# A decoder layer with experts: mixer, routing and row scatter re-staged, with residual sums moved to TensorE

## What was changed

The five-stage division of the first part is redrawn, and the order inside a step is new on all engines; there are 12 steps and not 13, all written out.

- The convolution and the keys go from stage 1 to stage 0 on VectorE, and other stages likewise one down.
- The weight of the first head norm is folded into a second centring matrix CW; TensorE makes the centred and weighted `mem` with it after ScalarE has read the first centring. VectorE multiplies by `r2`, adds the bias row and multiplies by `qn`. The two products `qw` and `qb` on GpSimd are gone.
- TensorE adds the residual X2 into PSUM with an identity matmul; VectorE reads the statistics from PSUM; ScalarE copies the sum back to X2 after them.
- The ranks are made from the four one-hots directly; the tile `sel` is gone, and `selg` is reduced from 128x256.
- There are two payload tiles (PAY0 in the upper part of WGU), two sets of `place` and two semaphores. Five experts and not seven lie outside the shared part; the last part of the weights is loaded in two pieces.
- The loads of `x` for group 1 and of the context for group 1 are issued earlier.

```diff
-ELOW = 7
+ELOW = 5
...
-            if not (isinstance(g, int) and g == 0):
-                engine.wait_ge(scattered, landed(g - 1))
+            if g >= 2:
+                engine.wait_ge(scattered[g % 2], landed(g // 2 - 1))
...
-        bt, gam, og, qw, qb = (high(G * C) for _ in range(5))
+        bt, gam, og = (high(G * C) for _ in range(3))
...
+        PART4 = taken[0]
+        PAY0 = high(G * TOPK * ROW).rearrange("p (q r) -> p q r", r=ROW)
...
-            sp.dma_start(WGU[:, PART3:], w_gu[:, PART3:]).then_inc(high_in, 16)
+            sp.dma_start(WGU[:, PART3:PART4], w_gu[:, PART3:PART4]).then_inc(high_in, 16)
+            sp.wait_ge(scattered[0], landed(NG // 2 - 1))
+            sp.dma_start(WGU[:, PART4:], w_gu[:, PART4:]).then_inc(high_in, 16)
...
# GpSimd
-                    nc.gpsimd.tensor_tensor(as_tok(qw), as_tok(qn), ROWS[:, 0:1, :].to_broadcast([P, G, C]),
-                                            ALU.mult).then_inc(qw_ready.sem, 1)
...
-                    nc.gpsimd.tensor_tensor(as_tok(qb), as_tok(qn), ROWS[:, 1:2, :].to_broadcast([P, G, C]),
-                                            ALU.mult).then_inc(qb_ready.sem, 1)
...
# TensorE
+            def plus_x2(dst, g, b):
+
+                return nc.tensor.matmul(as_tok(dst)[:, b, :], ident, X2[:, G * g + b, :], start=False, stop=True)
...
+                    gated.done(pe, i - 3)
...
+                            nc.tensor.matmul(as_tok(pM)[:, b, :], as_chan(yo)[:, k, b * T:(b + 1) * T], WO[:, k, :],
+                                             start=(k == 0), stop=False)
+                        last = plus_x2(pM, i - 3, b)
...
+                    memsq.done(pe, i - 2)
...
+                            last = nc.tensor.matmul(as_tok(pM)[:, b, c * P:(c + 1) * P], as_chan(mem)[:, c, b * T:(b + 1) * T],
+                                                    CW[:, c, :], start=True, stop=True)
+                    last.then_inc(mw_mm.sem, 1)
...
+                        nc.tensor.matmul(bank, TRI[:, 1, :], cum[:, :], start=True, stop=False)
+                        for k in range(TOPK):
+                            for e_ in range(b):
+                                nc.tensor.matmul(bank, TRI[:, 1, :], OH[:, e_, k * E:(k + 1) * E], start=False, stop=False)
+                            last = nc.tensor.matmul(bank, TRI[:, 0, :], OH[:, b, k * E:(k + 1) * E], start=False, stop=(k == TOPK - 1))
...
# ScalarE
+            def residual(g, src, ready):
+                nc.scalar.activation(X2[:, G * g:G * (g + 1), :], as_tok(src), ACT.Copy).then_inc(ready.sem, 1)
...
# VectorE
-                    nc.vector.tensor_tensor(x2_of(i - 4), as_tok(pT), x2_of(i - 4), ALU.add).then_inc(x2_ready.sem, 1)
...
-                    nc.vector.tensor_tensor(x2_of(i - 3), as_tok(pM), x2_of(i - 3), ALU.add).then_inc(x1_ready.sem, 1)
...
-                        nc.vector.tensor_reduce(sel[:], OH[:, :, :].rearrange("p b (k e) -> p b e k", k=TOPK), AX.X, ALU.add)\
...
+            def statistics_of(g, i, src):
+                dve.nop(nofuse=True)
+                for b in range(G):
+                    nc.vector.bn_stats(st[:, i, b, :], as_tok(src)[:, b, :]).then_inc(stats[i].sem, 1)
...
-            for i in range(5):
-                body(i)
-                if i == 1:
-                    fold_skip()
-            with dve.Fori(5, NG) as i:
-                body(i)
-            for i in range(NG, NG + 5):
+            for i in range(NG + 4):
                 body(i)
```

More of the change, by code:

```diff
@@ L330, in program @@
         normed = (xn_ready, q2_ready, h_ready)
-        scattered = sem("scattered")
+        scattered = [sem(f"scattered{i}") for i in range(2)]
+        cw_ready = sem("cw_ready")
         gu_in = sem("gu_in")
@@ L416, in _ @@
             sp.wait_ge(zeroed, 16)
-            sp.wait_ge(scattered, landed(NG - 1))
+            sp.wait_ge(scattered[0], landed(NG // 2 - 1))
+            sp.wait_ge(scattered[1], landed(NG // 2 - 1))
             for u in range(NB):
@@ L560, in feature @@
                 return xnT[:, k, b, KC - 1:]
+            def plus_x2(dst, g, b):
+                return nc.tensor.matmul(as_tok(dst)[:, b, :], ident, X2[:, G * g + b, :], start=False, stop=True)
             def body(i):
-                if active(i, 1):
-                    og_ready.done(pe, i - 2)
+                if active(i, 4):
+                    cv_ready.done(pe, i - 4)
+                    for b in range(G):
+                        for c in range(NC):
+                            nc.tensor.matmul(as_tok(pT)[:, b, c * P:(c + 1) * P], cv[:, (c * G + b) * P:(c * G + b + 1) * P], ident,
+                                             start=(c == 0), stop=False)
+                        last = plus_x2(pT, i - 4, b)
+                    last.then_inc(y2_tr.sem, 1)
+                if active(i, 3):
+                    gated.done(pe, i - 3)
+                    if first(i - 3):
+                        pe.wait_ge(const_in[5], 16 * 2)
+                    for b in range(G):
+                        for k in range(NC):
+                            nc.tensor.matmul(as_tok(pM)[:, b, :], as_chan(yo)[:, k, b * T:(b + 1) * T], WO[:, k, :],
+                                             start=(k == 0), stop=False)
+                        last = plus_x2(pM, i - 3, b)
+                    last.then_inc(wo_mm.sem, 1)
+                if active(i, 2):
+                    kv_ready.done(pe, i - 2)
+                    transposed(kv, pX, kv_tr)
+                if active(i, 1):
+                    xn_ready.done(pe, i - 1)
+                    if first(i - 1):
+                        pe.wait_ge(const_in[0], 16 * 2)
+                    transposed(xn, pV, xn_tr)
+                if active(i, 3):
+                    y_out.done(pe, i - 3, 5)
+                    if first(i - 3):
+                        pe.wait_ge(toep_ready, 2)
+                    toeplitz(6)
+                    y_out.done(pe, i - 3, 6)
+                    if first(i - 3):
+                        pe.wait_ge(toep_ready, 2)
+                    toeplitz(7)
+                if active(i, 1):
+                    xnT_ready.done(pe, i - 1)
+                    if first(i - 1):
+                        pe.wait_ge(const_in[1], 16 * 2)
+                    by_token(pK, feature, WQK[:, :, C:2 * C], k_mm)
+                if active(i, 4):
+                    h_ready.done(pe, i - 4)
+                    transposed(hn, pT, h_tr)
+                if active(i, 2):
+                    qn_ready.done(pe, i - 2)
+                    if first(i - 2):
+                        pe.wait_ge(const_in[2], 16 * 3)
+                    by_channel(pQ, WOG, sg, og_mm)
+                if active(i, 4):
+                    hT_ready.done(pe, i - 4)
+                    bt_ready.done(pe, i - 2)
+                    for b in range(G):
+                        for k in range(NC):
+                            last = nc.tensor.matmul(logits_f[:, b * E:(b + 1) * E], as_chan(hT)[:, k, b * T:(b + 1) * T],
+                                                    WRT[:, k, :], start=(k == 0), stop=(k == NC - 1))
+                    last.then_inc(lg_mm.sem, 1)
+                if active(i, 2):
+                    mem_ready.done(pe, i - 2)
+                    x1_ready.done(pe, i - 3)
+                    for b in range(G):
+                        for c in range(NC):
+                            last = nc.tensor.matmul(as_tok(pM)[:, b, c * P:(c + 1) * P], as_chan(mem)[:, c, b * T:(b + 1) * T],
+                                                    center, start=True, stop=True)
+                    last.then_inc(mem_tr.sem, 1)
+                if active(i, 3):
+                    q2_ready.done(pe, i - 3)
+                    transposed(xq, pT, q2_tr)
+                if active(i, 1):
+                    if first(i - 1):
+                        pe.wait_ge(half_set, 4)
+                    if first(i - 1):
+                        pe.wait_ge(const_in[1], 16 * 2)
+                    by_token(pV, feature, WV[:, :, :], v_mm)
+                if active(i, 2):
+                    memsq.done(pe, i - 2)
+                    if first(i - 2):
+                        pe.wait_ge(cw_ready, 1)
+                    for b in range(G):
+                        for c in range(NC):
+                            last = nc.tensor.matmul(as_tok(pM)[:, b, c * P:(c + 1) * P], as_chan(mem)[:, c, b * T:(b + 1) * T],
+                                                    CW[:, c, :], start=True, stop=True)
+                    last.then_inc(mw_mm.sem, 1)
+                if active(i, 1):
@@ L573, in body @@
                 if active(i, 1):
+                    xc_ready.done(pe, i - 1)
+                    if first(i - 1):
+                        pe.wait_ge(const_in[2], 16 * 3)
+                    by_channel(pV, WIG, sg, ig_mm)
+                if active(i, 4):
+                    rt.done(pe, i - 4, 4)
+                    for b in range(G):
+                        bank = ranks[:, b * E:(b + 1) * E]
```

(151 more changed lines are left out.)

372 lines of the change are left out of this document (101 added, 271 removed).

## The computation

```python
# x, ctx: (16, 128, 256) float32
n = norm(x)
xc = silu(causal_conv4(n))
q, k, v = l2(n @ Wq.T), l2(n @ Wk.T), n @ Wv.T
b = sigmoid(xc @ Wig.T + b_ig) * k * v
gamma = sigmoid(xc @ Wg.T + b_g)                     # one per head
mem = scan(lambda m, t: gamma[t] * m + b[t])         # over the tokens
o = gn(gn(mem, mn_w, mn_b) * q, gn_w, gn_b)
x = x + (o * sigmoid(xc @ Wog.T + b_og)) @ Wo.T
kv = einsum('bhil,bhjl->bijhl', ctx, ctx)            # 8x8 pairs a head
x = x + einsum('bijhl,bhil->bjhl', long_conv(kv, ssm_kernel) + D * kv, norm(x))
h = norm(x)
w, e = top_k(softmax(h @ router.T), 4); w /= w.sum()  # of 32 experts
x = x + sum_k w_k * (silu(h @ wg[e].T) * (h @ wu[e].T)) @ wd[e].T
```

## The kernel as it stood

| | |
|---|---|
| time, median of 3 runs | 562.38 us (562.24 to 564.26) |
| profiled execution | 566.37 us, its span 564.4 us |
| busy over the span | PE 400.2, DVE 411.4, POOL 294.3, ACT 262.8 us |
| granted TensorE clock, 180 to 220 us / 380 to 530 us | 0.91 / 1.00 |
| L1026 and L1048 (DVE, residual additions, 128x512) | 692 and 680 ns each |
| L1137 and L1044 (DVE, sums of the one-hots) | 571 and 209 ns each |
| L953 (DVE, statistics) | 414 ns each, two a group at each of three norms |
| L488 (POOL, one of two products with 128x512) | 2326 ns each, one of each a group |
| expert tiles in work | from 367.7 us |
| last addition and store | from 530 to 564.4 us |

### One profiled run, no edit

One profiled execution on the slowest core, in us unless ns is written; L12 is line 12 of the kernel. 1 busy time (PEld: TensorE's weight loads), 2 busy tenths in 40 slices (PEclk: granted clock), 3 DMA queues, 4 the chain that ended last, 5 costly groups with the idle time before them and its releaser, 6 DMA issues.

```text
span 564.4 us, 9682 instructions
## 1 busy us (share of the span) xinstructions
PE 400.2 (71%) x2195; PEld 348.8 (62%) x2196; DVE 411.4 (73%) x1044; ACT 262.8 (47%) x558; POOL 294.3 (52%) x351
## 2 busy tenths in 40 slices
PE   2678968689488684995857403099999999999500
PEld 1567857678387674874746302078888888888300
DVE  0595999999999999999998663135555555565388
ACT  2557656585575685765644422043434434333100
POOL 1361624537748748567583735526565655665500
PEclk9898979889698798897876555589999999999855
DMA  8868300000200101102001462565544444550098
GB/s 308 293 192 318 164 19 2 19 1 1 92 7 30 69 0 58 39 1 98 1 35 45 175 277 79 186 176 171 150 141 147 147 141 144 148 157 16 16 409 320
DMA packets 36031, 67.62 MB, mean 120 GB/s; under 512 B 6547, under 2 KB 27168, under 8 KB 35360
## 3 DMA queue, kind: packets, MB, share of 16 engines
q1 hardware_dynamic: 28320, 49.93, 26.6%
q0 software_dynamic: 7680, 17.33, 8.6%
HBM read 43.37 MB, written 28.05 MB: 127 GB/s over the span
## 4 chain that ended last, share of the span: by engine, by line
DVE 44%; PE 28%; issue 12%; POOL 6%; DMA 6%; SPq 2%; ACT 1%; DVEq 1%; POOLq 0%; ACTq 0%
PE pB L716 12%; PE pC L729 6%; DVE prod L976 5%; DVE WGU L1103 5%; POOL xs_scratch L481 4%; DVE prod L965 4%; DVE prod L968 3%; DVE WGU L1268 3%; PE pA L708 3%; DMA xs_scratch<-PAY,place 2%; DVE st L953 2%; POOL z_scratch L510 2%; DMA X<-in_x 2%; PE pY L724 2%; PE pY L555 2%
## 5 line engine op out<-in xcount | busy, mean ns | idle before, releaser
L510 POOL DMA_INDIRECT z_scratch<-YB,scol x96 | 94.5, 985 | 76.0 <-issue 52.2
L716 PE MATMUL pB<-WGU,YB 128*128 x384 | 99.9, 383 | 0.0
L481 POOL DMA_INDIRECT xs_scratch<-PAY,place x64 | 74.0, 1156 | 26.9 <-issue 19.3
L716 PEld LDWEIGHTS pB<-WGU,YB 128*128 128x128 f32 x384 | 73.5, 192 | 10.3 <-issue 0.4
L555 PE MATMUL pY<-YB,TOEP 128*128 128x144 f32 x256 | 64.1, 336 | 13.2 <-ACT YB L790 9.4
L1243 DVE COPY YB<-pY 128x128 f32<-128x128 f32 x96 | 28.0, 292 | 59.6 <-PE pY L724 59.4
L917 ACT ACTIVATE YB<-pB 128x128 f32<-128x128 f32 x96 | 26.7, 278 | 90.6 <-PE pB L716 90.5
L539 PE MATMUL pA<-WGU,WG 128*128 128x256 f32 x64 | 28.7, 626 | 44.2 <-DVE WGU L1150 44.2
L729 PE MATMUL pC<-WDN,YB 128*128 x192 | 57.9, 384 | 0.0
L555 PEld LDWEIGHTS pY<-YB,TOEP 128*128 128x128 f32 x256 | 46.0, 216 | 16.4 <-ACT YB L790 10.7
L470 POOL TENSOR_TENSOR YB<-ctx_f 128x512 f32<-128x512 f32 (+3 forms) x64 | 52.8, 858 | 5.3 <-PE pY L556 5.3
(11 more groups left out here) (162 smaller groups left out, 968.9 us busy)
## 6 DMA issues: line engine op xcount, KB each, us to landing
WGU<-z_scratch SPq DMA_DIRECT2D x16, 512.0 KB, 9.6
YB<-xs_scratch SPq DMA_DIRECT2D x48, 136.0 KB, 2.1
prod<-xs_scratch SPq DMA_DIRECT2D x48, 136.0 KB, 2.2
WGU<-in_w_gu SPq DMA_DIRECT2D x1, 5126.0 KB, 16.0
xs_scratch<-zeros SPq DMA_DIRECT2D x1, 4352.0 KB, 15.4
WDN<-in_w_dn SPq DMA_DIRECT2D x1, 4096.0 KB, 18.5
X<-in_x SPq DMA_DIRECT2D x8, 256.0 KB, 2.9
ctx_f<-in_ctx_t SPq DMA_DIRECT2D x8, 256.0 KB, 2.6
```

What stands on the lines that cost most here:

```text
L481: pool.indirect_dma_start(out=xs_dram, out_offset=bass.IndirectOffsetOnAxis(place[:, q:q + 1], 0), in_=PAY[:, q, :], in_offset=None).then_ ...
L510: pool.indirect_dma_start(out=z_dram, out_offset=bass.IndirectOffsetOnAxis(scol[:, u:u + 1], 0), in_=res[u % NR], in_offset=None, bounds_c ...
L716: last = nc.tensor.matmul(pB[:, (u % 2) * 512:(u % 2) * 512 + 2 * INNER], xgT[u % 2][:, k * P:(k + 1) * P], WGU_E[:, bass.ds(e * NC + k, 1 ...
```

## On the chip

Change in run time: -4.5%.

The changed kernel takes 537.76 us (median of 4 runs, 536.22 to 538.58) where the kernel before takes 562.31 us: a ratio of 0.9552, 95% interval 0.9519 to 0.9586, or 24.6 us less. The span of the profiled execution is 535.1 us, before 564.4 us. The tile loop of the second part starts at 337.4 us and not at 366.95 us, so the whole difference arises in the first part.

The account below looks back on a forecast made before the run. VectorE was taken to set the pace in the first part, the rest staying as it is. The sum was 562.4 - 11 - 11 - 6 - 2 + 4 = 536.4 us; predicted 536 us, 8 times in 10 between 519 and 552 us.

Parts of the forecast that it names:

- 1.9 us a group: First part, VectorE: the time expected back for each group once the two GpSimd products are gone.
- GpSimd's products: First part: without them VectorE gets 1.9 us a group back, less slowed pair products on GpSimd; 11 us.
- Residual additions and one-hot sum off VectorE: First part: two additions and the one-hot sum leave VectorE, wider `selg` gives back 0.3 us; about 11 us in all.
- The second payload tile: End of first part: with two payloads the last group is scattered about 6 us earlier, ending a 9.20 us wait.
- Writing out the loops of the steps, and the earlier loads: First part: the written-out steps and the earlier loads together are worth 2 us.
- Given back by a fuller TensorE: First part: TensorE gets some 3.5 us more a group, near 32 of 35 us, with in-order waits; 4 us lost.

## Afterwards

### Why the prediction was right, and where it missed

**The main cause, shown.** GpSimd multiplied two 128x512 tiles for each group, and the VectorE operations beside these products took that much longer. The changed kernel has no such products. With two of them, of use to nobody, put back into it, it took 552.95 us and not 537.76 us: 15.2 us, against the whole gain of 24.6 us. In that run a VectorE addition of 32 elements a partition took 2.54 us and not 0.19 us, and ended when both products had. VectorE's busy time over the whole span rose by 15.4 us, which is the whole loss. The Trainium skill, page "SBUF — State Buffer", section "SBUF: two separate sides", calls the port pair shared by the two engines "an exclusive lock, not a bandwidth split", held for a whole instruction; VectorE wants it for an operation in a 2-port perf mode, and for one with two SBUF inputs when the GpSimd operation reads SBUF. The trace agrees: 2.54 us is about the length of both products (2.26 us) and the addition's own time.

**It needed the new order as well.** With the products left out and all else as before, the kernel took 558.18 us, 4.2 us less, though VectorE's operations shrank as forecast. TensorE was waiting, in its fixed order, for the product of keys and values, which stood late in VectorE's order, and VectorE in turn waited for TensorE. With that product moved up too, 550.85 us, a ratio of 0.9764 to the kernel before, or 13.2 us less. The prediction took 1.9 us a group for granted as soon as the products were gone and saw no such wait behind VectorE; in the old order it would have missed by more than half. The changed kernel has the product in the early place. So the 15.2 us are the price of the products in the new order, and not what they cost in the old one.

**The five terms of the sum, one by one.**

- GpSimd's products, forecast at 11 us net: measured 15.2 us by putting them back. The mechanism was right and the size too small. In the kernel before, they met VectorE's large additions (which sum the second block's products) in six of eight groups, and leaving them out took 12.1 us off VectorE's busy time (411.4 to 399.3 us).
- Residual additions and one-hot sum off VectorE, forecast at 1.4 us a group and 11 us in all: this is the step that failed. With the two additions back on VectorE the kernel took 538.61 us, 0.9 us more, which is within the spread. VectorE's work does grow by 1.28 us a group and a turn by 0.95 us, so the forecast had the work right; it booked it as time. Over the run VectorE has 9.6 us less work in the changed kernel and waits 11.4 us more for TensorE, and at the end, where no other group hides the identity matmuls, they cost 2.3 us. The one-hot sum was not tried by itself; the profile bounds it: `sel` took 0.57 us and `selg` 0.21 us a group, and the wider `selg` takes 0.58 us, so 0.2 us a group is left, 1.6 us in all as an estimate.
- The second payload tile, forecast at 6 us: measured 2.8 us (540.60 us with one tile). The wait of 9.2 us in the chain was real, but behind it GpSimd needs 1.27 us for each scatter, and the last group's eight begin only when those of the group before are out, at 322.05 us, 1.3 us after their own payload is ready.
- Writing out the loops of the steps, and the earlier loads, forecast at 2 us: written out alone, the kernel before has a ratio of 0.9976 (0.9951 to 1.0001), about 1 us. The earlier loads were not tried by themselves.
- Given back by a fuller TensorE, forecast at 4 us from 3.5 us more work a group: a turn has 29.5 us of TensorE's work where it had 27.9 us, 1.6 us more, and lasts 34.1 us, not 32 of 35. A loss came all the same, the larger part of it outside the steady turns. VectorE waits for the identity matmuls ahead of its statistics for 13.6 us over the first part, 4.9 us of it between 60 and 275 us and the rest before and after, as the group of VectorE after shows (idle time last). This loss is already in the 0.9 us of the second term:

```profile
L998 DVE BATCH_NORM_STATS2 st<-pC 128x6 f32<-128x256 f32 x32 | 12.2, 423 | 13.6 <-PE pC L555 13.6
```

**What the sum left out.** The three parts undone one at a time account for 15.2 + 2.8 + 0.9 = 18.9 us, if such parts may be added. The other 5.7 us were not isolated. The writing out (about 1 us) and the one-hot sum (an estimate of 1.6 us) are in them; that the rest comes from the new order and the new stages is argued and not shown. For these the prediction had no term but the 2 us of the loads and the writing out.

In the profiles, 5.7 us are won before VectorE multiplies the second group's head norm with `r2`. VectorE's first convolution begins at 12.46 us in the kernel after, and before only at 19.79 us, behind the statistics of a second group whose data landed at 18.8 us. The timelines of VectorE, before, and below it after:

```profile
18.77 0.75 DVE L953 BATCH_NORM_STATS2 st<-X 128x6 f32<-128x256 f32 x2 [12.87 <-DMA X<-in_x]
```

```profile
12.46 2.56 DVE L1142 SCALAR_TENSOR_TENSOR WGU<-WGU,COLS 128x256 f32<-128x256 f32 x6 [6.76 <-ACT WGU L885]
```

It is tempting to call this the missing part, but most of the gain at the start comes without it. In the kernel before without the products and with the product of keys and values made earlier, the first convolution stands where it stood, and yet the first product with `r2` comes 1 us earlier than in the changed kernel (39.62 us):

```profile
19.59 2.43 DVE L1093 SCALAR_TENSOR_TENSOR WGU<-WGU,COLS 128x256 f32<-128x256 f32 x6
...
38.64 0.69 DVE L1120 TENSOR_TENSOR WGU<-pC,r 128x512 f32<-128x512 f32 x1
```

The second group's comes at 68.93 us there, against 72.51 us before and 66.81 us after: 3.6 of the 5.7 us. The products left out alone bring none of it (72.65 us). What the new stages bring of the remaining 2.1 us was not tested.

So 537.8 us against a forecast of 536 us is partly luck. The work taken off VectorE and what a fuller TensorE gives back were forecast at 7 us net and are worth 0.9 us, or 2.5 us with the estimate for the one-hot sum; the second payload tile was worth 3 us less than forecast. These 8 to 9 us were made up by the products, 4 us above their forecast, and by the parts that the sum did not have.

### What to carry to other kernels

Look at the durations of equal instructions in stretches where the neighbour works and where it doesn't: an operation that takes 2.07 us here and 1.12 us there is waiting while the page calls it busy, and small GpSimd work beside VectorE has to be priced at what it adds to VectorE. Before an expected saving on the busiest engine is booked, ask what the next engine waits for in its fixed order, since a producer that stands late for it can take most of the saving. Work moved off the busiest engine can pay in the steady state and still be dear at the end of the pipeline, where it is in the chain: here 0.95 us less a turn, and 2.3 us more at the end.

### What the runs showed of the hardware

A VectorE addition of 128x32 took 2.54 us beside two GpSimd products of 128x512 (2.26 us together), and in the changed kernel 0.19 us. Two long additions, 3.54 us by themselves, took 5.82 us beside two such products. Both lost 2.3 us, which is GpSimd's time and not a share of their own. In the same run a cast of 128x8, with a single input, took 1.19 us and not 0.18 us beside a product.

GpSimd's product pays too. In the kernel before, beside VectorE's long additions, each took 2.24 to 2.89 us in six groups, and 1.27 to 1.31 us in the first two groups, with no long addition beside it. Of those put back into the changed kernel all 16 took 1.15 to 1.17 us.

The changed kernel still pays this price elsewhere. GpSimd's products of the context pairs stayed, and the six operations of the convolution on VectorE take 4.95 us beside them, and 2.45 us for the second group, where they run alone. The timeline of the kernel after:

```profile
34.99 2.45 DVE L1142 SCALAR_TENSOR_TENSOR WGU<-WGU,COLS 128x256 f32<-128x256 f32 x6
...
192.07 4.95 DVE L1142 SCALAR_TENSOR_TENSOR WGU<-WGU,COLS 128x256 f32<-128x256 f32 x6
...
192.55 6.55 POOL L484 TENSOR_TENSOR YB<-ctx_f 128x512 f32<-128x512 f32 x8
```

What it would bring to move those products was not tried.
